# Expert stage: the gate and the sum with x are computed by VectorE for pairs of tiles, GpSimd only issues the stores

## The chip, the cores and the metric

The kernel runs on one core of one Trainium2 chip. The metric is the device time of one execution in microseconds (us), as the median of several runs. TensorE (PE) multiplies matrices, VectorE (DVE), ScalarE (ACT) and GpSimd (POOL) compute elementwise, SyncE (SP) issues transfers. Engines run their own programs in order and wait for one another on semaphores.

## The reference

```python
xn = layernorm(x)                       # x is (16, 512, 128), float32: 8192 tokens of width 128
s  = attn_ref(xn)                       # rmsnorm, linear recurrence over time, residual, rmsnorm, gated FFN, residual
g  = silu(ffn_ref(xn))                  # mixture of 8 experts, each token goes to its top 2
# ffn_ref: out = sum over the two chosen experts e of score_e * (relu(xn @ W1[e] + b1[e]) @ W2[e] + b2[e])
return x + s * g
```

## The kernel before

The first part (up to about 214 us of the profile) computes `s` for all tokens, finds each token's pair of experts, and scatters one row per token (s, x, the normalised x and the scores) into a table `slots` in DRAM. The rows of the table are sorted by pair of experts, padded so that each tile of 128 rows has one pair only. There are `SLOT_TILES` = 91 such tiles.

The second part is the expert stage, one step for each tile t of 128 rows. SP loads the tile in two pieces (`load_slots`, L279, and `load_sums`, L282, which holds s) into a ring of 16 places in the buffer `rows`. TensorE transposes the tokens of two tiles (L1253), multiplies by the first weights of both experts (`first_product`, L1263, into `hid`), and, after ScalarE's relu (L660), by the second weights (`second_product`, L1275, into `state` for even t and `ffn` for odd t). ScalarE also copies the weights that the tile needs (L644). VectorE makes the mixed bias (`bias_first`, L1032; `bias_second`, L1037) and adds the two weighted products to it (`add_low`, L1043; `add_high`, L1048): this is the experts' output `moe_of(t)`. ScalarE takes silu of two tiles at once (`moe_silu`, L664). Then GpSimd multiplies silu by s (`gated`, L473, one 128x128 operation for each tile), VectorE adds x (`add_x`, L1053, one 128x128 operation for each tile), and GpSimd issues the store of the tile's rows to their places in the output (`store`, L477, an indirect DMA).

The order on each engine is written out by hand. VectorE's step t is `bias_first(t+1)`, `add_low(t)`, `bias_second(t+1)`, `add_high(t)`, and then `add_x(t-6)` for the first 20 tiles and `add_x(t-4)` from there. GpSimd's step t is `gated(t)` and then `store(t-4)`, or `store(t-1)` from tile 20 on. `second_product(t)` waits for `add_high(t-2)`, since the two PSUM banks alternate; `first_product(t)` waits for the relu of tile t-4. `load_slots(t)` waits until the store of tile t-16 has landed.

Of the kernel before, what the change touches and what calls it, by code (L numbers as in the profile page):

```python
# [6 lines left out]
D = 128  # L7
# [13 lines left out]
SLOT_TILES = (B * T + PAIRS * (P - 1)) // P  # L21
# [5 lines left out]
S0, TOKEN = 0, D  # L27
X0, S_LO, S_HI = BLOCK, BLOCK + D, BLOCK + D + 1
# [3 lines left out]
RING = 16  # L32
# [7 lines left out]
ON_TIME = B - LATE  # L40
LONG_LAG = 20
W1_RING = 4

F32 = mybir.dt.float32
F32R = mybir.dt.float32r
# [2 lines left out]
ALU = mybir.AluOpType  # L48
ACT = mybir.ActivationFunctionType
# [7 lines left out]
def build(nc, x, log_lambda, B_w, C_w, D_skip, ssm_norm_w, ffn_norm_w, w1, w2, w3, Wg, W1, b1, W2, b2, out):  # L57
# [3 lines left out]
    with ExitStack() as ctx:  # L61
        def sb(name, shape, dt=F32):
            return ctx.enter_context(nc.sbuf_tensor(name, shape, dt))
# [4 lines left out]
        def sem(name):  # L68
            return ctx.enter_context(nc.semaphore(name))
# [3 lines left out]
        rows = sb("rows", [P, TILES, ROW])  # L73
        W2_all = sb("W2_all", [P, E, HC * D])
        W1_all, W1_row0 = sb("W1_all", [P, E, H]), sb("W1_row0", [P, E, H])
        W1_pair = [sb(f"W1_pair{i}", [P, 2, H]) for i in range(W1_RING)]
        hid_T, x_T = [sb(f"hid_T{i}", [P, 2 * H]) for i in range(2)], sb("x_T", [P, 4, P])
# [67 lines left out]
        def row_of(t):  # L145
            return rows[:, t % RING, :]

        def out_of(t):
            return rows[:, RING + t % RING, 2 * D:3 * D]

        def bias_of(t):
            return rows[:, 2 * RING + t % RING, 0:D]
# [1 line left out]
        def moe_of(t):  # L154
            return rows[:, 2 * RING + t % RING, D:2 * D]

        def silu_of(t):
            return rows[:, 2 * RING + t % RING, 2 * D:3 * D]

        def gated_of(t):  # L160
            return bias_of(t)

        def both_of(p):
            at = 2 * RING + 2 * p % RING
            tiles = slice(at, at + len(pair_tiles(p)))
            return rows[:, tiles, D:2 * D], rows[:, tiles, 2 * D:3 * D]

        def pair_tiles(p):
            return range(2 * p, min(2 * p + 2, SLOT_TILES))
# [38 lines left out]
        sums_loaded = x_loaded  # L208
        stored = [sem(f"stored{i}") for i in range(RING)]
        x_t, x_T_done, W1_picked, wide_mm, relu_done, moe_mm = sem("x_t"), sem("x_T_done"), sem("W1_picked"), sem("wide_mm"), sem("relu_done"), sem("moe_mm")  # L210
        bias_scaled, bias_mixed, low_done, moe_done = sem("bias_scaled"), sem("bias_mixed"), sem("low_done"), sem("moe_done")
        silu_done, gated_done, out_done = sem("silu_done"), sem("gated_done"), sem("out_done")
# [85 lines left out]
        def _(pool):  # L298
# [17 lines left out]
            at = 0  # L316
# [150 lines left out]
            for g in range(ON_TIME, B):  # L467
                scatter_sums(g)

            def gated(t):  # L470
                pool.wait_ge(sums_loaded[t % RING], 16 * (t // RING + 2))
                pool.wait_ge(silu_done, t // 2 + 1)
                nc.gpsimd.tensor_tensor(gated_of(t), row_of(t)[:, S0:S0 + D], silu_of(t), ALU.mult).then_inc(gated_done, 1)  # L473

            def store(t):
                pool.wait_ge(out_done, t + 1)
                nc.gpsimd.indirect_dma_start(  # L477
                    out_rows, bass.IndirectOffsetOnAxis(ap=row_of(t)[:, TOKEN:TOKEN + 1].bitcast(U32), axis=0),
                    out_of(t), None, bounds_check=B * T - 1, oob_is_err=False).then_inc(stored[t % RING], 16)

            for t in range(SLOT_TILES + 4):
                if t < SLOT_TILES:
                    gated(t)
                for u in range(SLOT_TILES):
                    if t == u + (4 if u < LONG_LAG else 1):
                        store(u)
            for i in range(RING):
                pool.wait_ge(stored[i], 16 * len(range(i, SLOT_TILES, RING)))

# [1 line left out]
        def _(act):  # L491
# [148 lines left out]
            def W1_pick(t, of):  # L640
                if t >= W1_RING:
                    act.wait_ge(wide_mm, t - W1_RING + 1)
                for k in range(2):
                    made = nc.scalar.activation(W1_pair[t % W1_RING][:, k], W1_all[:, bass.ds(of[k], 1), :].rearrange("p o h -> p (o h)"),  # L644
                                                ACT.Copy)
                made.then_inc(W1_picked, 1)
# [14 lines left out]

            def moe_silu(p):
                act.wait_ge(moe_done, pair_tiles(p)[-1] + 1)
                nc.scalar.activation(both_of(p)[1], both_of(p)[0], ACT.Silu).then_inc(silu_done, 1)  # L664

            act.wait_ge(b1_loaded, 16)
            act.wait_ge(experts_done, 1)
# [1 line left out]
            for t in range(-2, SLOT_TILES + 4):  # L669
                if (t + 2) % 4 == 0 and t + 2 < SLOT_TILES:  # L670
                    m = min(4, SLOT_TILES - t - 2)
                    _, numbers = nc.values_load_multi_w_load_instructions(
                        experts[0:1, 2 * (t + 2):2 * (t + 2 + m)], engines=[mybir.EngineType.Activation], min_val=0, max_val=E - 1,
                        skip_runtime_bounds_check_because="the table holds experts counted on the chip, 0 to 7")
                    for i in range(m):
                        of[t + 2 + i] = numbers[2 * i:2 * i + 2]
                if 0 <= t < SLOT_TILES:
                    relu(t)
                if t % 2 == 0 and t + 2 < SLOT_TILES:
                    x_T_copy(t // 2 + 1)  # L680
                if t + 2 < SLOT_TILES:
                    W1_pick(t + 2, of[t + 2])
                if t >= 3 and (t - 3) % 2 == 0 and t - 3 < SLOT_TILES:
                    moe_silu((t - 3) // 2)

        @block.vector
        def _(dve):
# [340 lines left out]
            def bias_first(t, of):  # L1028
                dve.wait_ge(slots_loaded[t % RING], 16 * (t // RING + 1))
                if t >= RING:  # L1030
                    dve.wait_ge(out_done, t - RING + 1)
                nc.vector.tensor_scalar(bias_of(t), b2_all[:, bass.ds(of[0], 1), :].rearrange("p o d -> p (o d)"),  # L1032
                                        row_of(t)[:, S_LO:S_LO + 1], None, ALU.mult).then_inc(bias_scaled, 1)

            def bias_second(t, of):
                dve.wait_ge(bias_scaled, t + 1)
                nc.vector.scalar_tensor_tensor(bias_of(t), b2_all[:, bass.ds(of[1], 1), :].rearrange("p o d -> p (o d)"),  # L1037
                                               row_of(t)[:, S_HI:S_HI + 1], bias_of(t), ALU.mult, ALU.add).then_inc(bias_mixed, 1)

            def add_low(t):  # L1040
                dve.wait_ge(moe_mm, t + 1)
                dve.wait_ge(bias_mixed, t + 1)
                nc.vector.scalar_tensor_tensor(moe_of(t), moe[t % 2][:, 0:D], row_of(t)[:, C_LO:C_LO + 1], bias_of(t),  # L1043
                                               ALU.mult, ALU.add).then_inc(low_done, 1)

            def add_high(t):
                dve.wait_ge(low_done, t + 1)
                nc.vector.scalar_tensor_tensor(moe_of(t), moe[t % 2][:, D:2 * D], row_of(t)[:, C_HI:C_HI + 1], moe_of(t),  # L1048
                                               ALU.mult, ALU.add).then_inc(moe_done, 1)

            def add_x(t):
                dve.wait_ge(gated_done, t + 1)
                nc.vector.tensor_tensor(out_of(t), gated_of(t), row_of(t)[:, X0:X0 + D], ALU.add).then_inc(out_done, 1)  # L1053

            dve.wait_ge(experts_done, 1)
            dve.wait_ge(b2_loaded, 16)
# [1 line left out]
            for t in range(-1, SLOT_TILES + 6):  # L1058
                if (t + 1) % 4 == 0 and t + 1 < SLOT_TILES:
                    m = min(4, SLOT_TILES - t - 1)  # L1060
                    _, numbers = nc.values_load_multi_w_load_instructions(
                        experts[0:1, 2 * (t + 1):2 * (t + 1 + m)], engines=[mybir.EngineType.DVE], min_val=0, max_val=E - 1,
                        skip_runtime_bounds_check_because="the table holds experts counted on the chip, 0 to 7")
                    for i in range(m):
                        of[t + 1 + i] = numbers[2 * i:2 * i + 2]
                if t + 1 < SLOT_TILES:
                    bias_first(t + 1, of[t + 1])
                if 0 <= t < SLOT_TILES:
                    add_low(t)
                if t + 1 < SLOT_TILES:  # L1070
                    bias_second(t + 1, of[t + 1])
                if 0 <= t < SLOT_TILES:
                    add_high(t)
                for u in range(SLOT_TILES):
                    if t == u + (6 if u < LONG_LAG else 4):
                        add_x(u)

        @block.tensor
        def _(pe):
# [176 lines left out]
            def first_product(t):  # L1256
                pe.wait_ge(x_T_done, t // 2 + 1)
                pe.wait_ge(W1_picked, t + 1)
                if t >= 4:
                    pe.wait_ge(relu_done, t - 3)  # L1260
                W = W1_pair[t % W1_RING][:].rearrange("p k h -> p (k h)")
                for c in range(2 * HC):
# [65 lines left out]
```

## Time and profile before

| | |
|---|---|
| median of 3 runs | 409.13 us (408.21 to 410.67) |
| profiled execution, its own time | 410.14 us |
| profiled execution, span of the core | 408.4 us |
| PE / PEld busy | 354.3 / 323.0 us |
| DVE busy | 286.2 us |
| ACT busy | 235.1 us |
| POOL busy | 304.6 us |

PEld is TensorE's weight load, which overlaps its matmuls. The busy time is that of the whole span; the span is cut into stages with other limits, so it says little by itself. Times in the trace count from the span's start. In rows of the trace an instruction group stands with its line, engine, operation and the tensors (out<-in), and in brackets how long the engine sat idle before it and what released it. `issue` means that it waited for nothing that the profile shows.

### The profile page before, as it was taken

What the parts mean: (1) busy time and instruction counts of PE and PEld (TensorE: products, weight loads), DVE (VectorE), ACT (ScalarE), POOL (GpSimd) and SP (SyncE); (2) the same over time, 40 slices, a digit from 0 to 9 for tenths busy, and PEclk for the clock granted to TensorE, in tenths of its full rate; (3) what the DMA queues carried; (4) which work ended last, traced back from release to release, by engine and by line L of the source; (5) the groups of instructions that cost most, each with busy time, mean ns of one, the idle gap of its engine ahead of it and who ended that gap; (6) DMA issues with size and microseconds to landing.
All of it is one profiled execution on the core that took longest, in us unless ns stands there. A gap on an engine that the chain in (4) does not pass through costs nothing.

```text
span 408.4 us, 9441 instructions
## 1 busy us (share of the span) xinstructions
PE 354.3 (87%) x2604; PEld 323.0 (79%) x2604; DVE 286.2 (70%) x1022; ACT 235.1 (58%) x679; POOL 304.6 (75%) x402
## 2 busy tenths in 40 slices
PE   0584796998998999999999999999999999999900
PEld 0571685787786878889889999999999999999900
DVE  4749579789776885864535776758888878878810
ACT  1532751863766246333337787777787787787600
POOL 3879749598889777787775577678878787787880
PEclk9999598999999999999999999999999999999965
DMA  7889999960230334453473455547645544542000
GB/s 194 219 233 327 349 350 362 356 189 22 98 121 0 113 144 159 157 191 141 152 229 115 107 133 143 141 106 191 163 133 139 160 133 122 130 115 70 3 0 0
DMA packets 59019, 63.38 MB, mean 155 GB/s; under 512 B 7698, under 2 KB 53998, under 8 KB 58967
## 3 DMA queue, kind: packets, MB, share of 16 engines
q1 hardware_dynamic: 50088, 44.76, 38.5%
q0 software_dynamic: 7392, 17.80, 12.0%
q8 instruction: 23, 0.38, 0.4%
q10 hardware_dynamic: 1488, 0.22, 0.3%
q14 instruction: 28, 0.23, 0.2%
HBM read 26.79 MB, written 37.71 MB: 158 GB/s over the span
## 4 chain that ended last, share of the span: by engine, by line
PE 53%; POOL 21%; issue 10%; DVE 7%; DMA 3%; SPq 1%; ACT 1%; POOLq 0%; DVEq 0%; ACTq 0%
PE hid L1263 17%; PE ffn L1275 9%; PE state L1275 9%; POOL slots L404 7%; PE ffn L1168 4%; POOL out_dram L477 2%; PE hid L1081 2%; POOL rows L353 2%; PE hid L1082 2%; PE hid L1083 2%; DMA gate<-in_L_attn_w_dram 1%; POOL a_all L329 1%; POOL rstd L336 1%; POOL rz L379 1%; PE inp L1253 1%
## 5 line engine op out<-in xcount | busy, mean ns | idle before, releaser
L477 POOL DMA_INDIRECT out_dram<-rows x91 | 92.5, 1016 | 32.3 <-issue 20.4
L1263 PE MATMUL hid<-x_T,W_pair 128*128 128x128 f32 x728 | 96.0, 275 | 0.0
L1263 PEld LDWEIGHTS hid<-x_T,W_pair 128*128 128x128 f32 x728 | 88.4, 192 | 0.0
L404 POOL DMA_INDIRECT slots<-rows,place_i x52 | 53.1, 1021 | 16.1 <-issue 15.3
L644 ACT ACTIVATE W_pair<-W_all 128x256 f32 x182 | 64.8, 408 | 0.0
L660 ACT ACTIVATE hid_T<-hid 128x512 f32<-128x512 f32 x91 | 54.3, 597 | 15.9 <-PE hid L1263 15.9
L556 ACT ACTIVATE gate<-hid 128x512 f32<-128x512 f32 (+1 forms) x48 | 28.1, 593 | 47.7 <-PE hid L1083 47.6
L473 POOL TENSOR_TENSOR rows<-rows 128x128 f32<-128x128 f32 x91 | 43.0, 473 | 10.2 <-ACT rows L664 4.3
L1275 PE MATMUL state<-W_all,hid_T 128*128 x368 | 48.8, 276 | 0.0
L1275 PE MATMUL ffn<-W_all,hid_T 128*128 x360 | 47.7, 275 | 0.6 <-DVE rows L1048 0.6
L1168 PE MATMUL ffn<-w2T,gate 128*128 128x128 f32 x372 | 47.7, 279 | 0.0
L1168 PEld LDWEIGHTS ffn<-w2T,gate 128*128 128x128 f32 x372 | 46.2, 196 | 1.2
L1275 PEld LDWEIGHTS state<-W_all,hid_T 128*128 128x128 f32 x368 | 44.8, 192 | 0.1
L1275 PEld LDWEIGHTS ffn<-W_all,hid_T 128*128 128x128 f32 x360 | 43.8, 192 | 0.8 <-issue 0.8
L870 DVE TENSOR_TENSOR gate<-hid,gate 128x512 f32<-128x512 f32 (+1 forms) x48 | 32.2, 684 | 15.2 <-PE hid L1083 12.3
L1032 DVE TENSOR_SCALAR rows<-W_row,rows 128x128 f32 x91 | 35.1, 386 | 4.2 <-DVE rows L1053 2.6
L1053 DVE TENSOR_TENSOR rows<-rows 128x128 f32<-128x128 f32 x91 | 29.5, 327 | 9.4 <-POOL rows L473 9.4
L1037 DVE SCALAR_TENSOR_TENSOR rows<-W_row,rows 128x128 f32<-128x128 f32 x91 | 34.7, 382 | 0.5 <-DVE rows L1032 0.2
L1043 DVE SCALAR_TENSOR_TENSOR rows<-state,rows 128x128 f32<-128x128 f32 x46 | 16.1, 349 | 23.6 <-PE state L1275 23.5
L1081 PE MATMUL hid<-z_hi,w1T_hi 128*128 128x512 f32 (+1 forms) x48 | 25.0, 520 | 3.8 <-DVE gate L870 3.5
L549 ACT ACTIVATE z_hi<-turn 128x512 fp32r<-128x512 f32 x16 | 9.5, 596 | 27.3 <-PE turn L1142 27.1
L511 ACT ACTIVATE rows<-rows,shift,a_all 128x128 f32<-128x128 f32 x56 | 22.4, 482 | 0.0
(192 smaller groups left out, 710.9 us busy)
## 6 DMA issues: line engine op xcount, KB each, us to landing
slots<-pad_row SPq DMA_DIRECT2D x7, 2535.0 KB, 24.2
rows<-slots SPq DMA_DIRECT2D x91, 130.0 KB, 2.3
rows<-slots SPq DMA_DIRECT2D x91, 65.0 KB, 2.2
rows<-in_L_attn_x_dram SPq DMA_DIRECT2D x16, 256.0 KB, 6.7
out_dram<-rows POOLq DMA_INDIRECT x91, 2.8
W_all<-in_L_ffn_W_dram SPq DMA_DIRECT2D x2, 512.0 KB, 7.8
W_row<-in_L_ffn_W_dram SPq DMA_DIRECT2D x2, 512.0 KB, 11.5
slots<-rows,place_i POOLq DMA_INDIRECT x64, 2.8
```

The costliest lines, as they stand in the source:

```text
L404: nc.gpsimd.indirect_dma_start(slots.ap(), bass.IndirectOffsetOnAxis(ap=place_i[:, t:t + 1], axis=0), rows[:, t, :], None).then_inc(scatte ...
L473: nc.gpsimd.tensor_tensor(gated_of(t), row_of(t)[:, S0:S0 + D], silu_of(t), ALU.mult).then_inc(gated_done, 1)
L477: nc.gpsimd.indirect_dma_start(out_rows, bass.IndirectOffsetOnAxis(ap=row_of(t)[:, TOKEN:TOKEN + 1].bitcast(U32), axis=0), out_of(t), None ...
L644: made = nc.scalar.activation(W1_pair[t % W1_RING][:, k], W1_all[:, bass.ds(of[k], 1), :].rearrange("p o h -> p (o h)"), ACT.Copy)
L660: nc.scalar.activation(hid_T[t % 2][:], wide[t % 4][:], ACT.Relu).then_inc(relu_done, 1)
L870: nc.vector.tensor_tensor(gate[n % GATES][0:k, :], hid[n % 2 * 2 + 1][0:k, :], gate[n % GATES][0:k, :], ALU.mult).then_inc(gv_done, 1)
L1032: nc.vector.tensor_scalar(bias_of(t), b2_all[:, bass.ds(of[0], 1), :].rearrange("p o d -> p (o d)"), row_of(t)[:, S_LO:S_LO + 1], None, AL ...
L1037: nc.vector.scalar_tensor_tensor(bias_of(t), b2_all[:, bass.ds(of[1], 1), :].rearrange("p o d -> p (o d)"), row_of(t)[:, S_HI:S_HI + 1], b ...
L1081: pe.matmul(out_ap, w_hi, v_hi, start=True, stop=False)
L1168: made = pe.matmul(bank[:, j * D:(j + 1) * D], gate[n % GATES][0:k, of], w2T[0:k, f, :], start=(f == 0), stop=(f == FC - 1))
L1263: made = pe.matmul(wide[t % 4][:, c * P:(c + 1) * P], W[:, c * P:(c + 1) * P], x_T[:, t % 4, :], start=True, stop=True)
L1275: made = pe.matmul(moe[t % 2][:, k * D:(k + 1) * D], hid_T[t % 2][:, (k * HC + c) * P:(k * HC + c + 1) * P], W, start=(c == 0), stop=(c == ...
```

## The change

VectorE takes over the product with s from GpSimd. It does product and sum for two tiles in one instruction each (128x256 elements; 46 pairs, the last with one tile), in `gate_and_add_x(p)`. GpSimd's program of the stage becomes 91 stores in a row, each waiting for its pair's sum. VectorE's new function stands in step 2p+6 for the first pairs and in step 2p+3 from pair 10 on. ScalarE's silu and the places in the buffer `rows` are the same.

```diff
+TILE_PAIRS = (SLOT_TILES + 1) // 2
...
-        def silu_of(t):
-            return rows[:, 2 * RING + t % RING, 2 * D:3 * D]
-
-        def gated_of(t):
-            return bias_of(t)
...
+        def pair_rows(p, ring):
+            at = ring * RING + 2 * p % RING
+            return rows[:, at:at + len(pair_tiles(p)), :]
...
+        def sums_of(p):
+            return pair_rows(p, 0)[:, :, S0:S0 + D]
...
+        def gated_of(p):
+            return pair_rows(p, 2)[:, :, 0:D]
...
-            def gated(t):
-                pool.wait_ge(sums_loaded[t % RING], 16 * (t // RING + 2))
-                pool.wait_ge(silu_done, t // 2 + 1)
-                nc.gpsimd.tensor_tensor(gated_of(t), row_of(t)[:, S0:S0 + D], silu_of(t), ALU.mult).then_inc(gated_done, 1)
-
             def store(t):
-                pool.wait_ge(out_done, t + 1)
+                pool.wait_ge(out_done, t // 2 + 1)
                 nc.gpsimd.indirect_dma_start(
                     out_rows, bass.IndirectOffsetOnAxis(ap=row_of(t)[:, TOKEN:TOKEN + 1].bitcast(U32), axis=0),
                     out_of(t), None, bounds_check=B * T - 1, oob_is_err=False).then_inc(stored[t % RING], 16)
 
-            for t in range(SLOT_TILES + 4):
-                if t < SLOT_TILES:
-                    gated(t)
-                for u in range(SLOT_TILES):
-                    if t == u + (4 if u < LONG_LAG else 1):
-                        store(u)
+            for t in range(SLOT_TILES):
+                store(t)
...
                 if t >= RING:
-                    dve.wait_ge(out_done, t - RING + 1)
+                    dve.wait_ge(out_done, (t - RING) // 2 + 1)
...
-            def add_x(t):
-                dve.wait_ge(gated_done, t + 1)
-                nc.vector.tensor_tensor(out_of(t), gated_of(t), row_of(t)[:, X0:X0 + D], ALU.add).then_inc(out_done, 1)
+            def gate_and_add_x(p):
+                for t in pair_tiles(p):
+                    dve.wait_ge(sums_loaded[t % RING], 16 * (t // RING + 2))
+                dve.wait_ge(silu_done, p + 1)
+                nc.vector.tensor_tensor(gated_of(p), sums_of(p), silus_of(p), ALU.mult).then_inc(gated_done, 1)
+                dve.wait_ge(gated_done, p + 1)
+                for t in pair_tiles(p):
+                    if t >= RING:
+                        dve.wait_ge(stored[t % RING], 16 * (t // RING))
+                nc.vector.tensor_tensor(outs_of(p), gated_of(p), x_of(p), ALU.add).then_inc(out_done, 1)
...
-                for u in range(SLOT_TILES):
-                    if t == u + (6 if u < LONG_LAG else 4):
-                        add_x(u)
+                for p in range(TILE_PAIRS):
+                    if t == 2 * p + 3 + min(3, max(0, LONG_LAG // 2 - p)):
+                        gate_and_add_x(p)
```

VectorE's program of two tiles in the expert stage, before (`rows<-rows` is the sum with x, `ffn` the product of an odd tile, `state` of an even one; an ISA row is a register set-up of the instruction under it):

```order
L1032 ISA
L1032 TENSOR_SCALAR rows<-W1_row0,rows 128x128
L1043 SCALAR_TENSOR_TENSOR rows<-ffn,rows 128x128
L1037 ISA
L1037 SCALAR_TENSOR_TENSOR rows<-W1_row0,rows 128x128
L1048 SCALAR_TENSOR_TENSOR rows<-ffn,rows 128x128
L1053 TENSOR_TENSOR rows<-rows 128x128
```

The same place in the changed program (its lines 1035, 1046, 1040 and 1051 are the four functions of before; 1058 is the product with s, 1063 the sum with x):

```order
L1035 ISA
L1035 TENSOR_SCALAR rows<-W1_row0,rows 128x128
L1046 SCALAR_TENSOR_TENSOR rows<-ffn,rows 128x128
L1040 ISA
L1040 SCALAR_TENSOR_TENSOR rows<-W1_row0,rows 128x128
L1051 SCALAR_TENSOR_TENSOR rows<-ffn,rows 128x128
L1058 TENSOR_TENSOR rows<-rows 128x2x128
L1063 TENSOR_TENSOR rows<-rows 128x2x128
L1035 ISA
L1035 TENSOR_SCALAR rows<-W1_row0,rows 128x128
L1046 SCALAR_TENSOR_TENSOR rows<-state,rows 128x128
```

Before, the sum with x closed each step; now product and sum of a pair stand together behind the `add_high` of an odd tile, and an even tile's step has neither.

The end of VectorE's program, now:

```order
L1046 SCALAR_TENSOR_TENSOR rows<-ffn,rows 128x128
L1040 ISA
L1040 SCALAR_TENSOR_TENSOR rows<-W1_row0,rows 128x128
L1051 SCALAR_TENSOR_TENSOR rows<-ffn,rows 128x128
L1058 TENSOR_TENSOR rows<-rows 128x2x128
L1063 TENSOR_TENSOR rows<-rows 128x2x128
L1046 SCALAR_TENSOR_TENSOR rows<-state,rows 128x128
L1051 SCALAR_TENSOR_TENSOR rows<-state,rows 128x128
L1058 TENSOR_TENSOR rows<-rows 128x2x128
L1063 TENSOR_TENSOR rows<-rows 128x2x128
L1058 TENSOR_TENSOR rows<-rows 128x128
L1063 TENSOR_TENSOR rows<-rows 128x128
```

The pair of tiles 86 and 87 now stands ahead of tile 90's two sums, and the last two pairs behind them, where five sums with x closed the program before.

## Rows read from the trace of the kernel before

**Rows 1.** Page, the span in 40 slices of 10.2 us, busy tenths.

```profile
PE   0584796998998999999999999999999999999900
POOL 3879749598889777787775577678878787787880
```

**Rows 2.** Windows: start:end, length, PE, PEld, DVE, ACT, POOL busy, clock, DMA, GB/s.

```profile
262.00:284.00 22.00, 21.26 (x188) 20.91 (x187) 15.64 (x55) 16.65 (x45) 16.62 (x22) 1.00 0.54 145
330.00:376.00 46.00, 46.00 (x415) 46.00 (x413) 36.41 (x122) 36.28 (x97) 35.93 (x50) 1.00 0.46 118
```

**Rows 3.** The chain that ended last: start, us, what; two steps of one line 3.79 us apart.

```profile
224.60 0.89 PE hid L1263 x8
...
228.39 0.89 PE hid L1263 x8
...
```

**Rows 4.** The tail in order of time: start, us, engine, line, [idle before <-releaser].

```profile
387.34 0.34 DVE L1048 SCALAR_TENSOR_TENSOR rows<-ffn,rows 128x128 f32<-128x128 f32 x1
387.90 0.34 DVE L1043 SCALAR_TENSOR_TENSOR rows<-state,rows 128x128 f32<-128x128 f32 x1
388.27 0.35 DVE L1048 SCALAR_TENSOR_TENSOR rows<-state,rows 128x128 f32<-128x128 f32 x1
393.84 1.04 POOL L477 DMA_INDIRECT out_dram<-rows  x1 [0.17 <-issue]
395.54 1.04 POOL L477 DMA_INDIRECT out_dram<-rows  x1 [0.17 <-issue]
396.89 0.97 POOL L477 DMA_INDIRECT out_dram<-rows  x1 [0.30 <-issue]
```

**Rows 5.** TensorE's one wait in the expert stage, from the waits: total us, times, longest.

```profile
PE ffn L1275 <- DVE rows L1048: 0.6, 1, 0.6
```

**Rows 6.** VectorE in order of time, two tiles without contention, then the one self-wait.

```profile
241.59 0.35 DVE L1043 SCALAR_TENSOR_TENSOR rows<-ffn,rows 128x128 f32<-128x128 f32 x1 [0.32 <-PE ffn L1275]
...
242.12 0.34 DVE L1048 SCALAR_TENSOR_TENSOR rows<-ffn,rows 128x128 f32<-128x128 f32 x1
242.38 0.29 DVE L1053 TENSOR_TENSOR rows<-rows 128x128 f32<-128x128 f32 x1
242.59 0.28 DVE L1032 TENSOR_SCALAR rows<-W_row,rows 128x128 f32 x1
...
270.98 0.28 DVE L1032 TENSOR_SCALAR rows<-W_row,rows 128x128 f32 x1
271.18 0.35 DVE L1043 SCALAR_TENSOR_TENSOR rows<-state,rows 128x128 f32<-128x128 f32 x1
...
```

**Rows 7.** VectorE's 128x256 sum of two operands, and its wait for its own result.

```profile
L885 DVE TENSOR_TENSOR rows<-state,rows x1: 425/425/425, 212.9 to 212.9; 128x256 f32<-128x256 f32 x1
...
215.84 0.35 DVE L1037 SCALAR_TENSOR_TENSOR rows<-W_row,rows 128x128 f32<-128x128 f32 x1 [0.16 <-DVE rows L1032]
```

**Rows 8.** Where VectorE's instructions lie in time beside GpSimd's.

```profile
298.86 1.03 POOL L477 DMA_INDIRECT out_dram<-rows  x1 [1.32 <-ACT rows L664]
299.15 0.77 DVE L1032 TENSOR_SCALAR rows<-W_row,rows 128x128 f32 x1 [0.15 <-DVE rows L1053]
...
377.49 1.01 POOL L477 DMA_INDIRECT out_dram<-rows  x1 [0.25 <-issue]
...
377.81 0.63 DVE L1037 SCALAR_TENSOR_TENSOR rows<-W_row,rows 128x128 f32<-128x128 f32 x1
...
317.93 0.52 DVE L1053 TENSOR_TENSOR rows<-rows 128x128 f32<-128x128 f32 x1
...
319.25 1.01 POOL L477 DMA_INDIRECT out_dram<-rows  x1 [0.95 <-DVE rows L1053]
```

**Rows 9.** Groups by line, 240 to 400 us: count, busy us, mean ns.

```profile
L1032 DVE TENSOR_SCALAR rows<-W_row,rows 128x128 f32 x77 | 30.5, 396 | 3.0 <-DVE rows L1053 2.6
L1037 DVE SCALAR_TENSOR_TENSOR rows<-W_row,rows 128x128 f32<-128x128 f32 x78 | 30.2, 388 | 0.2
L1053 DVE TENSOR_TENSOR rows<-rows 128x128 f32<-128x128 f32 x85 | 27.8, 329 | 9.4 <-POOL rows L473 9.4
```

More of the change, by code:

```diff
@@ L155, in moe_of, with x_of, outs_of, moes_of @@
             return rows[:, 2 * RING + t % RING, D:2 * D]
-        def silu_of(t):
-            return rows[:, 2 * RING + t % RING, 2 * D:3 * D]
-        def gated_of(t):
-            return bias_of(t)
[L163 to L166, printed above, removed]
+        def pair_rows(p, ring):
[3 more added lines that the diff above has]
+            return pair_rows(p, 0)[:, :, S0:S0 + D]
+        def x_of(p):
+            return pair_rows(p, 0)[:, :, X0:X0 + D]
+        def outs_of(p):
+            return pair_rows(p, 1)[:, :, 2 * D:3 * D]
+        def gated_of(p):
+            return pair_rows(p, 2)[:, :, 0:D]
+        def moes_of(p):
+            return pair_rows(p, 2)[:, :, D:2 * D]
+        def silus_of(p):
+            return pair_rows(p, 2)[:, :, 2 * D:3 * D]
         def pair_tiles(p):
@@ L663, in moe_silu @@
                 act.wait_ge(moe_done, pair_tiles(p)[-1] + 1)
-                nc.scalar.activation(both_of(p)[1], both_of(p)[0], ACT.Silu).then_inc(silu_done, 1)
+                nc.scalar.activation(silus_of(p), moes_of(p), ACT.Silu).then_inc(silu_done, 1)
             act.wait_ge(b1_loaded, 16)
```

## The prediction, made before the changed kernel ran

> **What bounds the kernel now.** I read the page's slices first, then the stages by windows, then the chain of waits from its end, then what each engine waits for. The slices show TensorE at 9 from 235 us to 388 us and at 0 behind that, while GpSimd goes on at 8 for another slice [rows 1]. So there are two stages to cost: the loop over the 91 tiles, and a tail without TensorE.
>
> In the loop TensorE is busy for all of 46 us out of 46, VectorE for 36.4, GpSimd for 35.9 [rows 2]. The chain of waits runs through TensorE there, and the same product returns after 3.79 us for two tiles [rows 3]. That is the period that the other engines have to keep. TensorE waits for somebody once only: 0.6 us for VectorE's `add_high` [rows 5], in the window from 262 to 284 us where it is busy for 21.26 us of 22 [rows 2]. Around it VectorE stood before its sums with x and waited 9.4 us for GpSimd's products, L473 [rows 9]. GpSimd had come behind and pulled VectorE, and through it TensorE, with it.
>
> In the tail the chain goes over to GpSimd. VectorE starts the last tile's `add_high` at 388.27 us, but the last store starts at 396.89 us [rows 4]: GpSimd still has a product and a store for tile after tile, 1.70 us each (395.54 - 393.84), and only the last two stores, with no product between them, stand 1.35 us apart (396.89 - 395.54) [rows 4]. What follows the last store, 408.4 - 396.9 = 11.5 us from its start to the span's end, I take as fixed: it has one instruction, its transfer and the program's end in it.
>
> **The change, part by part.** Sums are made against the profiled execution, 410.14 us by its own time (span 408.4). That is 1.01 us above the median of 409.13, so the same gain is then taken off the median.
>
> *GpSimd loses 91 products.* In the loop this is worth only the stall that they caused: 0.6 us [rows 5]. I take 0.6; the window allows 0.74 (22 - 21.26, [rows 2]), and the lower bound is 0, if VectorE causes a stall of its own there. Otherwise GpSimd's time in the loop lies beside TensorE's and pays nothing.
>
> *VectorE gets 46 products and 46 wide sums for 91 narrow sums.* Without contention the starts of a tile's instructions follow each other by 0.53 for `add_low` and `bias_second` together, 0.26 for `add_high`, 0.21 for the sum with x, 0.20 for `bias_first` [rows 6]: 1.20 us, 2.40 for two tiles. Now: the four others cost 2 x (0.53 + 0.26 + 0.20) = 1.98. The trace has no 128x256 operation of this kind with both operands in SBUF. The nearest is L885, 0.425 us, with one operand in PSUM [rows 7]; from below, a narrow sum takes 0.28 to 0.29 [rows 6], so two of them side by side are 0.57; I take 0.425, as the element count decides and the narrow forms from PSUM and from SBUF are close (0.35 with three operands, 0.29 with two, [rows 6]). The sum waits for the product of the same pair on the same engine, directly ahead of it: 0.16 us, as before L1037 [rows 7]. So product 0.425 + 0.16, and the sum holds up the next start by 0.21 + (0.425 - 0.29) = 0.34: together 0.93. The pair costs 1.98 + 0.93 = 2.9 us of 3.79. The second wide instruction's waits for the stores of 16 tiles earlier are met long before, since `load_slots` of the same tile has waited for them.
>
> *Contention.* 0.9 us of room must hold VectorE's delays beside GpSimd. The rows show them: a `bias_first` that starts 0.29 us into a store takes 0.77 us in place of 0.28, to the store's end; a two-operand `bias_second` 0.63 in place of 0.34; a sum with x 0.52 in place of 0.29 [rows 6, 8]. Over the loop their means are 396, 388 and 329 ns [rows 9], above the quiet 280, 340 and 290 by 0.12, 0.05 and 0.04: 0.2 us a tile, 0.4 a pair, from products and stores together. Below, the products' part goes and 0.2 is left. Above, each of the pair's two stores holds one `bias_first` (0.49) and one two-operand instruction (0.29): 1.6. The stores' place decides. GpSimd's store starts 0.80 us after the sum that released it when GpSimd was idle (317.93 + 0.52 to 319.25, [rows 8]). The `bias_first` right behind the pair's sum is through by then; the one after the next `add_high` starts about 1.0 us later and may be held for up to 0.49; one of `bias_second` and the wide product may lose 0.3. I take 0.7: 3.6 us of 3.79, and TensorE does not wait. If VectorE runs up to 1.5 us late it still costs nothing, because `second_product(t)` needs `add_high(t-2)`, whose product ended 3.79 - 0.89 = 2.9 us earlier [rows 3]; `add_low` to the end of `add_high` takes 0.53 + 0.34 = 0.87 of that [rows 6], and I leave 0.5 for the signals both ways.
>
> The Trainium skill, "SBUF — State Buffer" (section "Who interferes with whom"), says that a VectorE instruction with two SBUF inputs contends with a GpSimd instruction that reads SBUF, and that whoever issues first blocks the other fully. It also infers that descriptor generation needs the write interface only, by which a two-input instruction would pass a store. Rows 8 speak against that inference: 0.63 us beside a store and nothing else. By the full-block rule each of the pair's wide instructions could wait for most of a store; that is the slow rival below, and the sums of this section stand without it.
>
> *The tail.* TensorE ends 0.6 us earlier, so `add_high(89)` starts at 387.34 - 0.6 = 386.74 [rows 4]. The pair 86/87 follows it at once: product from 387.00, sum from 387.58, done at 388.00. Its first store starts 0.80 later, at 388.8; the stores of 84/85 were issued a period earlier and are through (388.8 - 3.79 + 2 x 1.35 = 387.7). From then GpSimd has five stores in a row (86 to 90) at 1.35 [rows 4], the last at 388.8 + 4 x 1.35 = 394.2. VectorE is ahead of them: `add_low(90)` 387.9, `add_high(90)` 388.3, then the pair 88/89 from 388.6 to 389.6 and tile 90 to about 390.3, needed by 391.5 and 394.2. The last store starts at 394.2 instead of 396.89 [rows 4]: 2.7 us earlier, of which 0.6 comes from the loop and 2.1 from the tail. If stores follow each other faster than at 1.35 (the last one's 0.97 plus its idle 0.30 is 1.27, [rows 4]), it is 3.0; if the release latency is 0.4 longer and the stores are 1.4 apart, 2.1.
>
> Sum: 410.14 - 2.7 = 407.4 for a like execution, and **409.13 - 2.7 = 406.4 us for the median**. What a measurement of this kernel can tell from no change is about 0.5%, 2.05 us: under 407.1 is faster, above 411.2 slower.
>
> **Rivals.**
>
> *A. The tail gives less than worked out.* VectorE comes to the end late, by the lateness that costs TensorE nothing (up to 1.5 us). Every store of the tail waits for the pair 86/87, so its lateness goes over one to one: last store at 394.2 + 0.7 to 1.5. For it: VectorE's room is 0.2 to 0.7 us a period by my sum, so it can stand 1 us behind at odd tiles without being slower on the whole. Against it: before, VectorE is idle for a fifth of the loop (36.4 of 46 us busy, [rows 2]), and a pair's work goes in ahead of the even tile, where TensorE takes two transposes more. Gain 2.7 - 1.1 = 1.6: 407.5 us; from 407.1 to 408.5 (1.5 late and the 0.6 given back).
>
> *B. VectorE becomes the bound.* Mechanism: two stores back to back, 0.80 to 3.1 us behind every pair's sum, hold both `bias_first`, and both wide instructions stand in one. Then the pair costs 2.9 + 2 x 0.49 + 0.3 = 4.2 us, 0.4 above TensorE's period; over 45 pairs 18 us, less the 1.5 of lateness and the tail's 2.1: 409.13 + 14.4 = 423.5 us. It decides when the holds pass 0.97 us a pair (0.89 of room, and (1.5 + 2.1) / 45 = 0.08 for what may be lost before the whole is slower). At holds of 1.1 it gives 409.13 + 45 x 0.21 - 3.6 = 415 us. Against it: a late VectorE releases its stores later as well, so the stores keep their place against its chain; they can hold the second `bias_first`, not the first, which is done before the first store starts. For it: holds of 0.63 and 0.77 are in the rows.
>
> *C. The time after TensorE is not set by GpSimd's issue.* If what ends last is the transfers and the end of the program, the tail gains nothing and only the 0.6 us is left: 408.5 us. Against it: the last store's row stands 8.6 us behind VectorE's last `add_high` [rows 4], and nothing but GpSimd's own work lies between them.
>
> **How the numbers follow.** The forecast 0.61, with its own range of 405.3 to 407.1; A 0.20; C 0.08; B 0.11, of which a half below 415. Faster by over 0.5%: the forecast and a little of A's edge, 0.64. Slower: B, 0.09 (a part of it stays within). Within 0.5%: 0.27. The range reaches down to 404.8, by the 3.0 us gain, the 0.74 for the stall and the scatter of single runs (408.21 to 410.67 before), and up to 409.3 to hold A and C with half a scatter; B above it and a little below are what is left out.
>
> **What would show it.** In the profile of after: L1058 and L1063 at 0.42 us each when quiet, the second 0.16 us behind the first; TensorE at 46 of 46 us in the loop and no wait for `add_high`; `bias_first` (now L1035) with a mean of 0.35 to 0.55 us; stores in twos with 0.3 us between, the first 0.80 us behind the sum; behind the end of TensorE five stores in a row with the last at 394. TensorE waits for L1051 that come back every pair would show B; a first tail store later than 389.5 would show A; an unchanged end of the span with an earlier last store would show C.

## The result, and the profile after

The changed kernel takes 405.61 us in the median of 4 runs (405.11 to 406.03), the kernel before 409.19 us (408.21 to 410.67). The ratio is 0.990 with an interval of 0.9882 to 0.9918: 3.6 us, forecast 2.7. Beside the experiments it was measured again (0.9916, 0.9893 to 0.9939).

The profiled execution took 405.11 us, span 403.3 us, 5.1 us less than before. This is more than the medians differ by, and the difference lies ahead of the expert stage: the first expert product starts at 212.55 us instead of 214.03. In the 14 profiles of this study that start varies from 212.3 to 214.4 us, whatever the kernel, so I leave it out and compare two other lengths: the **loop**, from the first product of the expert stage (L1263; here L1273) to the end of TensorE's last row, and the **tail**, from there to the start of the last store. What follows the last store's start is 11.5 us in all 14 (11.52 to 11.55). The first and the last row of the loop and the last store are:

```profile
212.55 1.95 PE L1273 MATMUL hid<-x_T,W_pair 128*128 128x128 f32 x16
...
383.92 1.15 PE L1285 MATMUL state<-W_all,hid_T 128*128 x8
...
391.75 0.98 POOL L484 DMA_INDIRECT out_dram<-rows  x1 [0.30 <-issue]
```

The loop is 383.92 + 1.15 - 212.55 = 172.52 us (before 173.77), the tail 391.75 - 385.07 = 6.68 us (before 9.09). So 1.25 us come from the loop and 2.41 from the tail, 3.66 in all, which is the difference of the medians.

The page's slices, as in [rows 1]: GpSimd has gone from 7 and 8 to 4 and 5 in the loop, TensorE has not changed.

```profile
PE   0585696998998999999999999999999999999910
...
POOL 3778859599889777787775144675455455455460
```

The stages by windows, the same as in [rows 2] (columns: start:end, length, busy us of PE, PEld, DVE, ACT, POOL, granted clock, DMA share, GB/s):

```profile
262.00:284.00 22.00, 22.00 (x200) 22.00 (x199) 17.38 (x59) 17.54 (x47) 13.34 (x14) 1.00 0.64 175
...
330.00:376.00 46.00, 46.00 (x415) 46.00 (x414) 35.74 (x122) 36.33 (x97) 24.42 (x25) 1.00 0.41 106
```

TensorE is busy for all of the 22 us in which it missed 0.74, and in the whole expert stage the profile lists no wait of TensorE for another engine. VectorE took over a product from GpSimd and is as busy as before (35.7 us of 46, before 36.4). Two tiles of its program in order of time show why, and GpSimd's stores beside them:

```profile
342.48 0.35 DVE L1046 SCALAR_TENSOR_TENSOR rows<-ffn,rows 128x128 f32<-128x128 f32 x1 [0.27 <-PE ffn L1285]
342.75 0.34 DVE L1040 SCALAR_TENSOR_TENSOR rows<-W_row,rows 128x128 f32<-128x128 f32 x1
343.01 0.35 DVE L1051 SCALAR_TENSOR_TENSOR rows<-ffn,rows 128x128 f32<-128x128 f32 x1
343.27 0.42 DVE L1058 TENSOR_TENSOR rows<-rows 128x256 f32<-128x256 f32 x1
343.72 0.43 DVE L1063 TENSOR_TENSOR rows<-rows 128x256 f32<-128x256 f32 x1
344.06 0.28 DVE L1035 TENSOR_SCALAR rows<-W_row,rows 128x128 f32 x1
...
345.27 0.28 DVE L1035 TENSOR_SCALAR rows<-W_row,rows 128x128 f32 x1
...
344.94 1.01 POOL L484 DMA_INDIRECT out_dram<-rows  x1 [1.49 <-DVE rows L1063]
346.25 0.98 POOL L484 DMA_INDIRECT out_dram<-rows  x1 [0.30 <-issue]
```

The wide product takes 0.42 us, the wide sum 0.43, and the sum starts 0.45 us behind the product: the wait for the product's result adds 0.03 behind its end, not the 0.16 of [rows 7]. The first store starts 0.79 us behind the sum (343.72 + 0.43 to 344.94). The groups by line, 240 to 400 us, answer to [rows 9]:

```profile
L1040 DVE SCALAR_TENSOR_TENSOR rows<-W_row,rows 128x128 f32<-128x128 f32 x77 | 26.5, 344 | 0.4 <-issue 0.2
L1035 DVE TENSOR_SCALAR rows<-W_row,rows 128x128 f32 x77 | 22.5, 292 | 7.3 <-issue 5.9 <-DVE rows L1063 1.3
```

`bias_first` has come from 396 ns to 292, `bias_second` from 388 to 344: near their quiet 280 and 340. The idle time ahead of `bias_first` is 7.3 us, before 3.0 [rows 9]; most of it is 0.35 us at a time, ahead of the `bias_first` that follows the load of the experts' numbers, once in four tiles.

The tail, as in [rows 4]:

```profile
384.61 0.35 DVE L1051 SCALAR_TENSOR_TENSOR rows<-ffn,rows 128x128 f32<-128x128 f32 x1
384.87 0.42 DVE L1058 TENSOR_TENSOR rows<-rows 128x256 f32<-128x256 f32 x1
...
385.32 0.43 DVE L1063 TENSOR_TENSOR rows<-rows 128x256 f32<-128x256 f32 x1
...
386.54 1.04 POOL L484 DMA_INDIRECT out_dram<-rows  x1 [1.41 <-DVE rows L1063]
...
387.89 0.98 POOL L484 DMA_INDIRECT out_dram<-rows  x1 [0.30 <-DVE rows L1063]
389.18 0.98 POOL L484 DMA_INDIRECT out_dram<-rows  x1 [0.30 <-issue]
390.46 0.98 POOL L484 DMA_INDIRECT out_dram<-rows  x1 [0.30 <-issue]
```

The pair 86/87 is summed right behind `add_high(89)`, and from its first store on GpSimd issues five in a row, the first two 1.35 us apart and the others 1.28 to 1.29.

### The profile page after: what moved, and what is told of

It reads as the page before. It is cut to its first block, busy times and chain, and to the rows that moved or that the text cites. A ratio compares the mean times of both kernels' runs of the same rounds, so it can differ in the third digit from the quotient of the medians.

```text
span 403.3 us, 9344 instructions
## 1 busy us (share of the span) xinstructions
PE 353.1 (88%) x2604; PEld 322.1 (80%) x2604; DVE 286.9 (71%) x1023; ACT 235.0 (58%) x679; POOL 259.8 (64%) x311
## 4 chain that ended last, share of the span: by engine, by line
PE 68%; POOL 13%; DVE 7%; issue 5%; DMA 2%; ACT 1%; SPq 1%; POOLq 0%; DVEq 0%; ACTq 0%
PE hid L1273 20%; PE state L1285 10%; PE ffn L1285 10%; PE ffn L1178 7%; PE hid L1091 4%; PE hid L1092 4%; PE hid L1093 4%; POOL slots L416 3%; POOL rows L365 2%; DMA gate<-in_L_attn_w_dram 2%; PE turn L1152 2%; POOL a_all L341 1%; POOL rstd L348 1%; PE inp L1263 1%; POOL rz L391 1%
## 5 line engine op out<-in xcount | busy, mean ns | idle before, releaser
L484 POOL DMA_INDIRECT out_dram<-rows x91 | 90.7, 997 | 83.2 <-DVE rows L1063 64.3
L1273 PE MATMUL hid<-x_T,W_pair 128*128 128x128 f32 x728 | 96.0, 275 | 0.0
L1273 PEld LDWEIGHTS hid<-x_T,W_pair 128*128 128x128 f32 x728 | 88.5, 192 | 0.0
L1178 PE MATMUL ffn<-w2T,gate 128*128 128x128 f32 x372 | 46.6, 275 | 0.0
L1178 PEld LDWEIGHTS ffn<-w2T,gate 128*128 128x128 f32 x372 | 45.3, 192 | 1.2
L1035 DVE TENSOR_SCALAR rows<-W_row,rows 128x128 f32 x91 | 27.1, 297 | 9.1 <-issue 7.7
L1040 DVE SCALAR_TENSOR_TENSOR rows<-W_row,rows 128x128 f32<-128x128 f32 x91 | 31.3, 344 | 0.7 <-issue 0.2
L1046 DVE SCALAR_TENSOR_TENSOR rows<-ffn,rows 128x128 f32<-128x128 f32 x45 | 15.8, 351 | 17.3 <-PE ffn L1285 16.7
L368 POOL TENSOR_TENSOR rows<-rows 128x512 f32<-128x512 f32 x16 | 20.8, 1297 | 1.3
```

Of the source, the lines that this page charges most:

```text
L484: nc.gpsimd.indirect_dma_start(out_rows, bass.IndirectOffsetOnAxis(ap=row_of(t)[:, TOKEN:TOKEN + 1].bitcast(U32), axis=0), out_of(t), None ...
L1178: made = pe.matmul(bank[:, j * D:(j + 1) * D], gate[n % GATES][0:k, of], w2T[0:k, f, :], start=(f == 0), stop=(f == FC - 1))
L1273: made = pe.matmul(wide[t % 4][:, c * P:(c + 1) * P], W[:, c * P:(c + 1) * P], x_T[:, t % 4, :], start=True, stop=True)
```

## The experiments

All but one were timed in five rounds against the kernel before, `e6_four_more` in three. The table gives the ratio to the kernel before and the two lengths read from the profile.

| kernel | median us | ratio (95%) | loop us | tail us |
|---|---|---|---|---|
| before | 409.2 to 409.5 | 1 | 173.77 | 9.09 |
| changed | 405.61 | 0.990 (0.9882-0.9918) | 172.52 | 6.68 |
| e1_no_switch | 410.71 | 1.0038 (1.0022-1.0054) | 172.52 | 11.48 |
| e2_short_lag | 408.10 | 0.9975 (0.9963-0.9988) | 172.52 | 9.08 |
| e3_old_tail | 407.84 | 0.9970 (0.9954-0.9985) | 172.52 | 8.99 |
| e4_new_tail | 407.47 | 0.9961 (0.9947-0.9976) | 173.71 | 7.27 |
| e5_two_more | 418.55 | 1.0233 (1.0212-1.0254) | 184.52 | 7.39 |
| e6_four_more | 459.02 | 1.1221 (1.1193-1.1249) | 223.96 | 8.86 |
| e7_narrow | 405.11 | 0.9909 (0.9887-0.9930) | 172.52 | 6.89 |
| e8_early_tail | 403.47 | 0.9858 (0.9839-0.9878) | 172.52 | 4.84 |
| e9_load_moved | 413.31 | 1.0102 (1.0079-1.0125) | 179.60 | 7.39 |
| e10_after_again | 405.86 | 0.9916 (0.9893-0.9939) | 172.56 | 6.68 |
| e11_both_small | 405.93 | 0.9923 (0.9898-0.9947) | 172.52 | 7.29 |
| e12_early_again | 404.07 | 0.9874 (0.9852-0.9896) | 172.52 | 4.83 |

**Where the stall in the loop comes from.** The prediction had said that GpSimd came behind and pulled VectorE and TensorE with it. GpSimd's rows of the kernel before around the stall, in order of time, show where it came behind:

```profile
262.42 1.01 POOL L477 DMA_INDIRECT out_dram<-rows  x1 [0.28 <-issue]
266.20 0.97 POOL L477 DMA_INDIRECT out_dram<-rows  x1 [2.78 <-DVE rows L1053]
267.19 0.47 POOL L473 TENSOR_TENSOR rows<-rows 128x128 f32<-128x128 f32 x1
267.83 1.04 POOL L477 DMA_INDIRECT out_dram<-rows  x1 [0.16 <-issue]
269.18 1.06 POOL L477 DMA_INDIRECT out_dram<-rows  x1 [0.30 <-issue]
```

Up to 263 us it keeps pace. Then it is idle for 2.78 us ahead of a store, and has two stores for each product behind it. This is the place where the lags change, at tile 20: a store is queued behind the product of the next tile although VectorE makes its sum three steps later, and the products of the following tiles stand behind that store. So GpSimd did come behind, but because it stood still. Two kernels move the switch, with one number:

```diff
-LONG_LAG = 20
+LONG_LAG = 91
```

> The kernel before with LONG_LAG 91 in place of 20: GpSimd's products and VectorE's narrow sums stay, but the lags of store and sum (4 and 6 tiles) never change. Theory: the one stall of TensorE in the loop of before (0.6 us of waiting, some 1.1 us in all) comes from the switch of the lags at tile 20, where a store is put behind a sum that VectorE makes three tiles later. Then the loop from the first expert product to TensorE's end becomes about 172.4 us, as in the changed kernel, against 173.6. In the tail GpSimd has its products done when the silus come and then four or five stores in a row at 1.3 us each, so the last store starts 7 to 8.5 us behind TensorE's end against 9.1 before. Time ratio to before 0.993 to 0.997. Rival: the stall is GpSimd being too slow with products and stores at any lag; then TensorE waits again somewhere and the ratio is 1.00.

> The kernel before with LONG_LAG 0: the short lags (store 1, sum 4 tiles) from the first tile on. Theory of the switch: no switch and no stall of TensorE in the loop once it runs, tail as before (9.1 us), ratio about 0.997, unless the first products wait for the late load of s and hold VectorE at the start. Rival, GpSimd too slow: the short lags leave it no room at the start, TensorE waits for add_high several times and the kernel is slower, 1.003 or more.

Without a switch the loop is 172.52 us both times, that of the changed kernel, with GpSimd still computing every product. So the 1.25 us were the price of the switch, not of GpSimd's speed. `e2_short_lag` (LONG_LAG = 0) is as expected, 0.9975. In `e1_no_switch` the loop is right and the tail wrong: 11.48 us where I had written 7 to 8.5, and the kernel is slower than before. Its last rows on GpSimd:

```profile
391.30 0.46 POOL L473 TENSOR_TENSOR rows<-rows 128x128 f32<-128x128 f32 x1
391.93 1.04 POOL L477 DMA_INDIRECT out_dram<-rows  x1 [0.17 <-issue]
393.28 0.97 POOL L477 DMA_INDIRECT out_dram<-rows  x1 [0.31 <-issue]
394.55 0.98 POOL L477 DMA_INDIRECT out_dram<-rows  x1 [0.30 <-issue]
395.83 0.97 POOL L477 DMA_INDIRECT out_dram<-rows  x1 [0.30 <-issue]
397.11 0.97 POOL L477 DMA_INDIRECT out_dram<-rows  x1 [0.30 <-issue]
```

The product of tile 90 stands in the program behind all stores up to tile 85. With a lag of four, five stores follow the last product where the kernel before has two, and from the last product's start to the last store's it is 5.81 us (397.11 - 391.30) instead of 1.97, 3.84 more. The last product itself starts 5.66 us behind TensorE's end instead of 7.12, 1.46 less. Together that is the 2.4 us. The last product of the kernel before:

```profile
394.92 0.46 POOL L473 TENSOR_TENSOR rows<-rows 128x128 f32<-128x128 f32 x1
```

I had let the products be done first, which the written order does not allow.

**What the tail is made of.** `e3_old_tail` is the changed kernel with the products of tiles 84 to 90 back on GpSimd; `e4_new_tail` is the kernel before with only the last three pairs as in the change. The core of the second:

```diff
             for t in range(SLOT_TILES + 4):
-                if t < SLOT_TILES:
+                if t < VE_FROM:
                     gated(t)
...
-                for u in range(SLOT_TILES):
+                for u in range(VE_FROM):
                     if t == u + (6 if u < LONG_LAG else 4):
                         add_x(u)
+                for p in range(VE_FROM // 2, (SLOT_TILES + 1) // 2):
+                    if t == 2 * p + 3:
+                        gate_and_add_x(p)
```

> The changed kernel, but the products of tiles 84 to 90 on GpSimd and their sums narrow on VectorE, in the order of before. Theory: the gain has two parts, the stall in the loop (1.2 us) and the tail (2.4 us). This keeps only the first: loop 172.4 us, tail from TensorE's end to the last store's start 8.8 to 9.1 us against 6.7 changed, ratio to before 0.997 (changed 0.991). Rival: the gain in the tail is not from GpSimd's products but from its smaller backlog after the loop; then the tail here is near 7 us and the ratio near 0.992.

> The kernel before with the change for the last pairs only (tiles 86 to 90: product and sum for pairs on VectorE, behind the step where the changed kernel has them). Theory: loop with its stall, 173.6 us, tail 6.7 to 7.2 us (GpSimd may have a backlog of a store), ratio to before 0.994 to 0.995. Rival (backlog): tail stays above 8 us, ratio 0.998 or more.

Both came out on the theory's side: tail 8.99 with an unburdened loop ahead of it, 7.27 with the old loop ahead. The products standing between the last stores make the tail, not a backlog. The 0.6 us by which 7.27 is above the 6.68 of the changed kernel are one store more in the last row of stores, six instead of five, and it is no backlog either. GpSimd stands idle ahead of it:

```profile
387.09 0.28 DVE L1055 TENSOR_TENSOR rows<-rows 128x128 f32<-128x128 f32 x1
...
386.52 1.01 POOL L479 DMA_INDIRECT out_dram<-rows  x1 [0.24 <-issue]
388.16 0.97 POOL L479 DMA_INDIRECT out_dram<-rows  x1 [0.64 <-DVE rows L1068]
```

The store at 388.16 is that of tile 85. It starts 0.79 us behind the end of this tile's narrow sum (387.09 + 0.28), the latency from sum to store seen above; the row names L1068, whose sum ends later than the store starts. In this kernel the sum of tile 85 stands in step 89, right ahead of the pair 86/87; the changed kernel sums the pair 84/85 in step 87. `e11_both_small` then puts the two small edits together, LONG_LAG = 0 and the new tail, and leaves 86 of 91 products on GpSimd.

> The kernel before with LONG_LAG 0 and only the last three pairs (tiles 86 to 90) summed as in the change; GpSimd keeps 86 of its 91 products. Theory: the whole gain of the change is the stall at the switch of the lags (1.25 us) and the tail, so this reaches it: loop 172.5 us, tail 7.3 us as in the kernel with the new tail alone, ratio 0.992 to 0.993, within 0.6 us of the changed kernel. Rival: something in the loop besides gains from taking the products off GpSimd; then it stays 1 us or more behind.

0.9923 against 0.9916 for the changed kernel on the same chip, loop 172.52 us, tail 7.29. The tail is 0.6 us longer than in the changed kernel, by the same late store of tile 85 (GpSimd is idle for 0.64 us ahead of it here too); the medians, 0.07 us apart, do not show it. Taking the 86 other products off GpSimd gives nothing in the loop, and what is left in the tail is the place of a sum.

**How much room VectorE has.** Rival B needed stores that hold VectorE. `e5_two_more` and `e6_four_more` repeat each pair's product and change nothing in the output:

```diff
-                nc.vector.tensor_tensor(gated_of(p), sums_of(p), silus_of(p), ALU.mult).then_inc(gated_done, 1)
-                dve.wait_ge(gated_done, p + 1)
+                for i in range(3):
+                    nc.vector.tensor_tensor(gated_of(p), sums_of(p), silus_of(p), ALU.mult).then_inc(gated_done, 1)
+                    dve.wait_ge(gated_done, 3 * p + i + 1)
```

> The changed kernel, with each pair's product on VectorE made three times (two more wide two-operand instructions, 0.45 us each from start to start, 0.9 a pair). It asks how much room VectorE has. By the sum of the prediction (2.9 us quiet in a period of 3.79) the holds beside GpSimd decide: the changed profile shows almost none of them as work (bias_first 0.297 in the mean), about 0.2 us a pair as idle time ahead of it. Then 2.9 + 0.9 + at most 0.2 = 4.0 at worst: TensorE hardly waits (0 to 8 us in all), the tail is 0.9 us longer: 406.5 to 414 us. Rival B (stores hold VectorE by 0.7 us or more a pair, only hidden so far): 2.9 + 0.9 + 0.7 = 4.5, 45 x 0.7 less the 1.5 of lateness: 435 us or more.

> The same with four more products a pair, 1.8 us. VectorE must be the bound: 2.9 + 1.8 = 4.7 a pair without holds, 0.9 above TensorE's period, 45 x 0.9 - 1.5 + 1.8 in the tail = 41 us more: about 446 us. With 0.2 of holds a pair 455, with 0.7 (rival B) 477 us. The period read from the profile gives the holds directly.

418.55 and 459.02 us: above what I had written for small holds (414, 455), far under rival B (435, 477). The trace gives the size exactly. In `e5_two_more` the sums of pairs follow each other by 3.67 and 4.30 us in turn, in `e6_four_more` by 4.59 and 5.22. The short one is quiet; less the extra products (0.46 us each, 4 x 0.46 = 1.84) it is 4.59 - 1.84 = 2.75 us for a pair. Every second pair costs 0.63 more. Rows of `e5_two_more`, a quiet pair and one that is not:

```profile
332.40 0.28 DVE L1035 TENSOR_SCALAR rows<-W_row,rows 128x128 f32 x1
...
336.50 0.50 DVE L1035 TENSOR_SCALAR rows<-W_row,rows 128x128 f32 x1 [0.35 <-issue]
336.71 0.34 DVE L1046 SCALAR_TENSOR_TENSOR rows<-ffn,rows 128x128 f32<-128x128 f32 x1
337.14 0.35 DVE L1040 SCALAR_TENSOR_TENSOR rows<-W_row,rows 128x128 f32<-128x128 f32 x1
...
332.30 0.98 POOL L484 DMA_INDIRECT out_dram<-rows  x1 [1.92 <-DVE rows L1064]
...
335.97 0.98 POOL L484 DMA_INDIRECT out_dram<-rows  x1 [1.32 <-DVE rows L1064]
```

The first `bias_first` starts 0.10 us into a store and takes 0.28. The second has the load of the experts' numbers ahead of it, starts 0.53 us into a store and ends at 337.00, when the store does (336.95). `e9_load_moved` takes the load away from there:

```diff
+                if t > 0 and t % 4 == 1 and t + 3 < SLOT_TILES:
+                    load_numbers(t + 3)
                 for p in range(TILE_PAIRS):
```

> The kernel with two more products a pair (418.6 us), and on VectorE the load of the experts' numbers (once in four tiles) moved from ahead of a bias_first to ahead of the pair's product. In the trace of that kernel VectorE's pairs take 3.67 and 4.3 to 4.4 us in turn. Theory: the quiet pair is 3.67 (under TensorE's 3.79); in every second pair the load puts bias_first 0.35 us later, out of the free first 0.1 us of a store into the part that holds it to the store's end. Without that, 3.67 and 3.67 + at most 0.35 in turn: at most 3.85 in the mean, loop 172.5 to 175 us against 184.5, about 408 us. Rival: the load itself costs 0.6 to 0.7 us wherever it stands; then loop 184 us and 418 us again.

From pair 12 on the sums now follow by 3.67 and 4.03 us in turn, two pairs in 7.70 instead of 7.97, and `bias_first` is quiet (median 279 ns). So of the 0.63 us the load itself is 0.36 and the hold by the store 0.27. The loop came to 179.60 us, not the 175 that I had written: in the first ten pairs the sums stand behind even tiles, the moved load stands ahead of a `bias_first` as before, and they still take 3.67 and 4.29. Each rival had a part of it.

**What the pairing buys.** `e7_narrow` keeps the place and splits both wide instructions by tile.

> The changed kernel with products and sums of single tiles on VectorE (four narrow instructions for a pair, same place). Asks what the pairing buys. Sum: two narrow products 0.52, wait 0.0 to 0.16, two narrow sums 0.47: about 1.1 a pair against 0.8 to 0.93. TensorE stays the bound, tail 0.2 to 0.4 us longer: ratio to the changed kernel 1.000 to 1.001. Rival: pairing is what keeps VectorE in time; then TensorE waits and it costs over 2 us.

405.11 us, loop the same, tail 0.21 us longer. In the loop the pairing saves VectorE time that nothing waits for.

**A faster tail.** With five stores in a row behind the pair 86/87, the tail depends on when that pair is summed:

```diff
-                    if t == 2 * p + 3 + min(3, max(0, LONG_LAG // 2 - p)):
+                    if t == 2 * p + (1 if p == 44 else 2 if p > 40 else 3 + min(3, max(0, LONG_LAG // 2 - p))):
```

> The changed kernel with the pairs from 41 on one step earlier on VectorE and the last full pair (88, 89) ahead of tile 90's sums. Theory: after the change the tail is set by when the pair 86/87 is summed and by five stores at 1.29 us. One step earlier the last store starts 1.8 us earlier (390.0 in the changed profile's time), so the tail from TensorE's end is 4.9 us against 6.7, the median 403.9 us. Rival: the sum then waits for a silu that is not there, TensorE's last products are held, and nothing or less is gained.

> The kernel with the earlier tail again (pairs from 41 on one step earlier, the last full pair ahead of tile 90's sums), now on one chip with the changed kernel: tail 4.8 us, 1.8 us below the changed kernel, ratio to before about 0.986.

Tail 4.84 and 4.83 us, 1.8 less than in the changed kernel, and 404.07 against 405.86 us on one chip (403.47 in the first run). This is the fastest version here. Its chain still ends in stores back to back:

```profile
386.59 0.98 POOL L484 DMA_INDIRECT out_dram<-rows  x1 [1.41 <-DVE rows L1063]
...
387.88 0.98 POOL L484 DMA_INDIRECT out_dram<-rows  x1 [0.30 <-issue]
...
389.17 0.98 POOL L484 DMA_INDIRECT out_dram<-rows  x1 [0.31 <-issue]
```

The changed kernel itself was one of that batch:

> The changed kernel itself beside the others on one chip: ratio to before 0.991, 405.5 us; loop 172.5 us, tail 6.7 us.

It repeats (405.86 us, loop 172.56, tail 6.68).

## Why the prediction was right

*What bounds it.* Right: TensorE in the loop, GpSimd's products and stores in the tail. The loop is 172.52 to 172.56 us in every kernel whose GpSimd order has no switch of lags and whose VectorE is not overloaded, so it is TensorE's own time.

*The stall, 0.6 us.* Right in kind, too small: 1.25. I took TensorE's one listed wait and named the window's 0.74 as the upper bound. The order of time has more of it; TensorE's rows of the kernel before:

```profile
273.73 1.06 PE L1263 MATMUL hid<-x_T,W_pair 128*128 128x128 f32 x8
275.38 1.15 PE L1275 MATMUL ffn<-W_all,hid_T 128*128 x8 [0.59 <-DVE rows L1048]
276.68 0.41 PE L1253 MATMUL inp<-ident,rows 128*128 128x128 f32 x2
```

Eight products take 0.89 us of TensorE from start to start [rows 3]. So the second row starts 0.76 us late (275.38 - 273.73 - 0.89) and the third 0.41 (276.68 - 275.38 - 0.89), 1.17 together. The other 0.08 come at the next `ffn` product; elsewhere in the loop TensorE's rows follow each other as in `e2_short_lag`. The row at 275.38 shows 0.59 us of idle time where the start is 0.76 late, so the listed wait is less than what it costs. "GpSimd had come behind" was not the cause: `e1_no_switch` and `e2_short_lag` remove the stall with GpSimd's work unchanged. It was the order at the switch, which the change happens to replace as well: that the change removes the stall was forecast for the wrong reason. The 9.4 us of [rows 9] were misread too. Only 3.7 of them lie around the stall; 5.7 are the four waits of 1.41 to 1.45 us behind TensorE's end.

*VectorE's pair, 2.9 us.* Measured 2.75. The term that was off is the wait of the sum for the product, 0.16 us from [rows 7]; it is 0.03. The wide instructions are 0.42 and 0.43 for the 0.425 taken.

*Contention, 0.7 us a pair.* Too large: 0.27 in every second pair when VectorE runs freely, 0.14 a pair. The step "the one after the next `add_high` may be held for up to 0.49" failed: in the changed kernel that `bias_first` starts 0.33 us into the store (345.27 beside 344.94) and takes 0.28 us, though one that starts 0.29 us in took 0.77 before [rows 8]. When VectorE is the bound, as in `e5_two_more`, it starts 0.10 us in. Only with the load of the experts' numbers ahead of it (0.36 us, which I had not counted) does it fall into the part of the store that holds it. Its mean is 0.29 us, below the 0.35 to 0.55 that the prediction gave as a sign. The other term, 0.3 us for a two-operand `bias_second` and the wide product, came from the 0.63 us of [rows 8], read as "beside a store and nothing else". Behind that store (377.49 + 1.01) GpSimd has a product in its program:

```profile
378.53 0.47 POOL L473 TENSOR_TENSOR rows<-rows 128x128 f32<-128x128 f32 x1
```

In the kernel before, 32 of the 115 two-operand instructions from SBUF that start inside a store and have only stores beside them are lengthened, by up to 0.32 us, and all 32 stores have a product next. In the eight kernels without products on GpSimd there are 899 such instructions, and two are lengthened, by 0.03 us, both starting in the first 0.01 us of a store. A product next is not enough: `e1_no_switch` has one behind its stores, and none is lengthened. What holds them stays open. The room is 3.79 - 2.75 - 0.18 - 0.14 = 0.7 us a pair, which agrees with `e5_two_more`, where 0.92 more is too much.

By the Trainium skill, "SBUF — State Buffer" (section "Who interferes with whom"), a `tensor_scalar` can run in a two-port mode and is then fully blocked by a GpSimd instruction issued first. The row at 336.50 agrees, 0.50 us to the store's end; the one at 345.27 does not, it starts behind the store's start and is not held. That a two-input instruction would pass a store, which the page infers and the prediction argued against, fits the changed kernel: 0.42 and 0.43 us for the wide instructions, and the 899 above.

*The tail, 2.1 us.* Measured 2.41. The release latency was right (0.79 for 0.80), the spacing of stores too large (1.35 taken, 1.29 for three of the four), and the product-to-sum wait again 0.13 too long.

*Rivals.* A did not occur: VectorE is on time at the end. C did not: 11.5 us follow the last store in every kernel. B did not: it needed holds of 0.97 us a pair, and they are 0.14; with 0.92 us more of work a pair VectorE does become the bound (`e5_two_more`). The forecast of 406.4 stands 0.8 us above the median: the stall was 0.65 undersized and the tail 0.3. The two sizes that were far off, contention and the stall, did little harm, because VectorE had room for either value of the first and the second is small.

## What to carry to other kernels

Read a hand-written order for the places where its lags change: a store that is queued before the step that makes its data stops everything behind it, and it looks like a slow engine in the totals. Cost the loop and the tail apart, by the first and last row of the bounding engine; of the 45 us by which GpSimd's busy time fell, the part in the loop was worth nothing, the five products around TensorE's end 1.8 us (9.09 - 7.27), and the other 0.6 us of the tail came from an earlier sum. Before work is moved to an engine with room, measure the room by adding work; here it was 0.7 us of 3.79, and the free choice of what to pair or split lay inside it.

## What the runs showed of the hardware

A `bias_first` (a `tensor_scalar` from SBUF) beside an indirect store on GpSimd costs nothing or up to 0.29 us in the kernels whose GpSimd only stores, by where it starts in the store: started up to 0.41 us in, it takes 0.28 us; started 0.47 us in or later, it does not end before 0.05 us behind the store's end (0.53 us in: 0.50). In the kernel before, with products between the stores, one that starts 0.29 us in takes 0.77 [rows 8]; why it is held there and not in the changed kernel is not shown. Two-operand instructions from SBUF are held, by up to 0.32 us, only in kernels with products between the stores; in the others a wide sum that starts up to 0.05 us ahead of a store takes up to 0.50 us in place of 0.43. A wait of a VectorE instruction for the one directly ahead, both of 128x256 elements, costs 0.03 us behind that one's end (0.45 from start to start for 0.42). The load of eight experts' numbers into registers costs VectorE 0.36 us whether a `bias_first` or a product stands behind it. Three products in a row delay a store beside them: 1.06 to 1.10 us against 0.98 in `e5_two_more`.
